# Every fourth copy of the transposed probabilities moved from ScalarE to VectorE, in the first cross attention

**Profiler page.** How to read it: one execution, slowest core, us unless ns; L and a number is a source line. 1 busy time by engine, 2 the same in 40 slices (tenths; PEclk the granted TensorE clock), 3 DMA queues, 4 the chain that set the end, 5 groups by cost and what they waited for, 6 DMA issues and landing times. The chain is left out here.

```text
span 3104.1 us, 45196 instructions
## 1 busy us (share of the span) xinstructions
PE 2495.0 (80%) x12893; PEld 1565.3 (50%) x12895; DVE 1878.6 (61%) x3883; ACT 1599.8 (52%) x3547; POOL 914.6 (29%) x795
## 2 busy tenths in 40 slices
PE   4899999997999996666768937878579476889883
PEld 2466666654666664444444523333256233555552
DVE  4688888785888886888873156776433621223234
ACT  2577777665777772788881115656235200223231
POOL 0344444433444442100000021100212065444443
PEclk8899999998999997666668958999679677999996
DMA  1122221002221211910000000000100053778775
GB/s 65 45 58 41 62 51 39 14 15 62 62 62 29 61 28 44 346 48 1 1 1 32 0 19 1 1 1 1 24 1 1 1 190 105 164 166 178 169 165 127
DMA packets 127072, 192.71 MB, mean 62 GB/s; under 512 B 17552, under 2 KB 88208, under 8 KB 125584
## 3 DMA queue, kind: packets, MB, share of 16 engines
q1 hardware_dynamic: 83696, 134.71, 15.6%
q0 software_dynamic: 23616, 33.24, 6.0%
q10 hardware_dynamic: 19584, 22.57, 2.7%
HBM read 123.23 MB, written 67.25 MB: 61 GB/s over the span
## 5 line engine op out<-in xcount | busy, mean ns | idle before, releaser
L238 DVE SCALAR_TENSOR_TENSOR h_pre<-h_px,h_par,h_pre 128x510 f32<-128x510 f32 (+2 forms) x384 | 286.3, 746 | 134.8 <-ACT h_pre L679 114.7
L572 POOL TENSOR_TENSOR h_mix<-h_decay,cb 128x768 f32<-128x768 f32 x128 | 235.2, 1837 | 422.1 <-ACT h_decay L660 422.1
L2834 POOL DMA_INDIRECT moe_sums<-ex_y,ex_sidx x132 | 205.5, 1557 | 246.2 <-DVE ex_y L3013 222.7
L604 PE MATMUL h_px<-x_cols,h_w 128*128 128x512 f32 x512 | 246.4, 604 | 21.4 <-DMA h_d<-d_skip 21.4
L609 PE MATMUL h_pz<-x_cols,h_w 128*128 128x512 f32 x512 | 243.9, 599 | 8.7 <-DVE h_gate L718 8.7
L639 PE MATMUL h_po<-h_wo,h_h 128*128 128x256 f32 x1024 | 241.7, 380 | 3.2 <-issue 3.2
L691 ACT ACTIVATE h_xt<-h_pxt,h_sel 128x128 f32<-128x128 f32 x512 | 146.3, 368 | 149.0 <-PE h_pxt L628 149.0
L2886 PE MATMUL ex_pg<-ex_w,ex_xT 128*128 x528 | 195.1, 493 | 19.7 <-issue 6.0
L1248 ACT ACTIVATE xq_ex<-xq_ps,xq_nmax,xq_qs 128x512 f32<-128x512 f32 x256 | 205.2, 844 | 3.3 <-DVE xq_nmax L1304 3.2
L3003 DVE COPY ex_wt<-ex_xg 128x1 f32 x132 | 20.3, 154 | 296.4 <-DMA moe_sums<-ex_y,ex_sidx 272.8
L639 PEld LDWEIGHTS h_po<-h_wo,h_h 128*128 128x128 f32 x1024 | 184.9, 190 | 23.6 <-issue 3.6
(11 more groups left out here) (391 smaller groups left out, 5636.5 us busy)
## 6 DMA issues: line engine op xcount, KB each, us to landing
h_cumb<-cum_rows SPq DMA_DIRECT2D x32, 1024.0 KB, 8.8
moe_tiles<-blank SPq DMA_DIRECT2D x4, 6642.0 KB, 44.9
ex_w<-moe_w SPq DMA_DIRECT2D x64, 352.0 KB
ex_xg<-moe_tiles ACTq DMA_DIRECT2D x136, 162.0 KB, 2.6
ex_wd<-moe_wd SPq DMA_DIRECT2D x64, 176.0 KB
h_w<-w_xg SPq DMA_DIRECT2D x8, 1024.0 KB, 11.3
moe_sums<-blank SPq DMA_DIRECT2D x2, 2176.0 KB, 27.2
h_wo<-w_out SPq DMA_DIRECT2D x8, 512.0 KB, 11.2
```

The source lines that it names most:

```text
L238: ins = dve.scalar_tensor_tensor(out=out[:, :, back:S], in0=src[:, :, 0:S - back], scalar=par[:, at + CK - 1 - back:at + CK - back], in1=o ...
L572: pool.tensor_tensor(mix[j % 2][:], decay[j][:], cbj, ALU.mult).then_inc(matched, 1)
L604: mm = pe.matmul(px[j % 2][:].rearrange("p u l -> p (u l)"), w_in[s.pg][:, k, j, 0, :], r.xT[:, k, s.p * 2 * S:(s.p + 1) * 2 * S], start=( ...
L2834: pool.indirect_dma_start(out=r.sums[i % 2][:, :], out_offset=bass.IndirectOffsetOnAxis(ap=sidx[i][:, 0:1], axis=0), in_=y[i % 2][:], in_o ...
```

**Starting point.**

| what | us |
|---|---|
| time, median of 3 runs | 3107.14 (3105.52 to 3108.02) |
| the profiled execution, its time | 3105.98 |
| the profiled execution, its span in the trace | 3104.1 |
| first start and last start of the copy of the transposed probabilities | 1254.5 and 1624.9 |
| VectorE, 1300 to 1600: maximum, rounding, scaling of the maximum (busy) | 124.6, 71.6, 34.3 |
| VectorE, 1300 to 1600: all its other operations (busy, summed) | 28.6 |
| ScalarE, 1300 to 1600: exponentials, copies of the probabilities (busy) | 163.6, 109.4 |

**Task.**

```python
q = (x @ Wq + bq).reshape(1, B * N, H, hd)
...
q = _fq_sym(q, axis=-1)
k = _fq_sym(k, axis=-1)
v = _fq_sym(v, axis=2)
attn = jnp.einsum('bhqd,bhkd->bhqk', q, k)
attn = jax.nn.softmax(attn.astype(jnp.float32), axis=-1)
attn = _fq_unsigned(attn, axis=-1)
out = jnp.einsum('bhqk,bhkd->bhqd', attn, v)
out = jnp.transpose(out, (0, 2, 1, 3)).reshape(B, N, C)
return out @ Wp + bp
```

**Change tried.** VectorE makes the copy of the items whose running number leaves 3 when divided by 4 (four of each batch), ScalarE makes the others. The semaphore that counted the copies becomes two, one for each engine. VectorE's copy is the first thing it does in a slot.

```diff
-        pkept = sem("pkept")
+        akept = sem("akept")
+        vkept = sem("vkept")
...
+        def by_vector(n):
+            return n % 4 == 3
+
+        def kept(eng, n):
+
+            if n >= 0:
+                if by_vector(n):
+                    eng.wait_ge(vkept, n // 4 + 1)
+                else:
+                    eng.wait_ge(akept, n + 1 - (n + 1) // 4)
...
             def turn_pr(s, d):
                 pe.wait_ge(rounded, s * ND + d + 1)
-                after(pe, pkept, s * ND + d - 1)
+                kept(pe, s * ND + d - 2)
...
             def mix(s, d):
                 u, h2 = divmod(d, XH2)
-                pe.wait_ge(pkept, s * ND + d + 1)
+                kept(pe, s * ND + d)
...
             def keep(s, d):
                 act.wait_ge(pturned, s * ND + d + 1)
                 after(act, mixed, s * ND + d - 1)
-                act.activation(prT[d % 2][:], pa[d % 2][:], ACT.Copy).then_inc(pkept, 1)
+                act.activation(prT[d % 2][:], pa[d % 2][:], ACT.Copy).then_inc(akept, 1)
...
                 for d in range(ND):
-                    if (s := due(turn, m, KEEP + d)) is not None:
+                    if (s := due(turn, m, KEEP + d)) is not None and not by_vector(s * ND + d):
                         keep(s, d)
...
+            def keep(s, d):
+                dve.wait_ge(pturned, s * ND + d + 1)
+                after(dve, mixed, s * ND + d - 1)
+                dve.tensor_copy(prT[d % 2][:], pa[d % 2][:]).then_inc(vkept, 1)
+
             for turn, m in slots():
+                for d in range(ND):
+                    if (s := due(turn, m, KEEP + d)) is not None and by_vector(s * ND + d):
+                        keep(s, d)
                 for d in range(ND):
                     if (s := due(turn, m, TOP + d)) is not None:
                         maxed(s, d)
```

**Forecast.** VectorE was taken as the new bound in place of ScalarE: 43.0 us of work plus 6 us of waits, 49 us a batch against 46.3, eight times 2.7 or about 21 us more. Forecast 3128 us, between 3106 and 3144.

**Effect.** Slower: a run takes 0.73% more time than it did.

The change made the kernel slower: 3129.37 us (median of 4 runs, 3125.39 to 3135.44) against 3107.58 us (median of 4 runs, 3105.52 to 3108.18). The ratio is 1.0073, with a 95% interval of 1.0054 to 1.0092. The profiled execution took 3135.44 us, with a span of 3133.6 us.

A forecast was written before the change was run, and what follows sets the result against it.

The forecast's parts named there:

- the total: Whole kernel: 3128 us forecast, between 3106 and 3144; faster 0.13, within 0.2% 0.14, slower 0.73.
- the stage: First to last copy of the transposed probabilities, 370 us in eight batches of 16 items; forecast to grow about 21 us.
- the copy is cheap on VectorE: VectorE's four moved copies a batch: 0.68 us each from PSUM, 2.7 us a batch.
- VectorE would stand still at the head of its slot: Copy right behind the rounding waits for TensorE's transposes (1.06 us): about 1.1, 0.5, 0.5 and some 4 us a batch.
- The price of the waits: VectorE's new waits, 6 us a batch, on 43.0 us of work: 2.7 us a batch longer, about 21 us in all.
- together 43.0 + 6 = 49 us a batch against 46.3: VectorE's work with the copies plus new waits, as new bound, against the present batch: eight times 2.7, about 21 us.
- The 46.3 us: Present batch of 16 items: the 370 us between first and last copy, over eight batches; ScalarE sets the pace.
- The work of 43.0: VectorE's work a batch: items 35.8 us and other operations about 4.5 us make 40.3 us; 43.0 us with the copies.
- item 15 carries most of it: Item 15's transposes lie behind the next query projection on TensorE; VectorE would stop some 4 us there.
- strongest way to the other side: New waits only replace idle time of ScalarE and VectorE; kernel ends near 3080 us; faster given 0.13.
- the 3.6 us a batch: ScalarE's issue time saved by losing four copies of about 0.91 us a batch.

**Why the prediction was right about the total and too small about the stage.**

**The main cause.** The slowdown comes from VectorE waiting for TensorE at a place where ScalarE depends on VectorE's next step. In 300 us of the stage VectorE stood idle 33.6 us ahead of 22 copies, waiting for their transposes, and ScalarE's waiting for maxima ahead of its exponentials went from 0.4 to 57.4 us. With the copy moved behind the rounding of its slot, the same 32 copies on VectorE cost nothing: 0.9987 times the kernel before (0.9968 to 1.0006), against 1.0073 for the change. With the wait put alone into the kernel before, and no work added, the stage grew by 20.9 us; with 0.69 us of work alone at the same places, by 8.8 us; the change itself lengthened it by 37.3 us. The two are not parts of the 37.3 us that must add up to it: in both, ScalarE still makes all its copies, and with the wait alone it waited only 9.8 us ahead of its exponentials. How much of the change's loss is wait and how much is work stays open; that the wait weighs more is what they show.

**That the copy is cheap on VectorE: right.** The prediction took 0.68 us from a copy of the same shape; it measured 0.69 us. The Trainium skill, "VectorE: DVE Perf Modes", section "Why PSUM operands drop a tier", says that a source in PSUM limits VectorE to two elements a cycle for bf16 and to one for f32. This trace agrees: 1024 bf16 elements a partition took 0.69 us out of PSUM, as long as 512 f32 elements in the second cross attention (0.69 us).

**That VectorE would stand still at the head of its slot: right, also in size.** The prediction put its waits for the transposes at 1.1, 0.5, 0.5 and some 4 us a batch, about 6 together. Two batches of the trace after show 0.59, 0.53, 1.30 and 4.75 us, and 0.60, none, 0.88 and 4.07 us for items 3, 7, 11 and 15; over 300 us it was 33.6 us, or 5.9 us a batch. The Trainium skill, "Perfetto Trace Analysis", section "Tensor Engine Instruction (MATMUL, LD_WEIGHTS)", says that VectorE and ScalarE take their instructions strictly in order. The trace agrees: a maximum whose scores were ready at 1399.91 us began at 1404.65 us, behind the copy that had waited 4.07 us.

**The price of the waits: too small.** The step that failed is "together 43.0 + 6 = 49 us a batch against 46.3": VectorE's work and its new waits, with VectorE as the new bound. It gives 2.7 us a batch and 21 us in all; the stage grew by 37.3 us, 4.7 us a batch over all eight and 5.2 us over the steady ones (47.9 us to 53.1 us, from item 15's copy in the first batch to that in the sixth). The 46.3 us is a mean that takes in the shorter last batches; against the steady 47.9 us the same sum would have given 1.1 us. The sum treated VectorE as an engine that, once it is the bound, has no other idle time. It kept some: 13.9 us ahead of the maximum, 8.7 us ahead of the rounding and 7.1 us ahead of scaling the maximum in 300 us, 5.3 us a batch. The work of 43.0, the waits of 5.9 and these 5.3 make 54.2 us, near the measured 53.1. All its idle time was 51.6 us in 300 us before, 8.2 us a batch, and 64.2 us after, 11.4 us a batch: of the 5.9 us of new waits only some 2.8 us took the place of old idle time. The engines take turns on an item: a maximum that is late makes the exponential late, and that makes the rounding late. Neither VectorE nor ScalarE is then busy throughout, and an added wait is only in part taken out of their slack. With four copies on VectorE in slots where it had no query, normalising or adding work, the batch still grew by 3.3 us.

**That item 15 carries most of it: wrong.** The prediction gave this item, the last of a batch, 4 of the 6 us of waits. With item 15 alone on VectorE, a batch grew by 2.1 us; with items 3, 7 and 11 alone, by 3.2 us. ScalarE had already stood 3.05 us behind the same query projection, so the long wait partly took the place of an old one: with item 15 alone on VectorE, ScalarE's waits ahead of copies fell from 33.7 to 17.2 us in 300 us. The short waits had no such old wait to replace: the trace before shows no wait of ScalarE ahead of its copies of items 3, 7 and 11.

**That the total was met is partly luck.** 3128 us was forecast and 3129.37 us measured, but the stage gave 37.3 us in the profiled executions and the median total only 22 us. Of the 15.5 us between them, 7.8 us were a shorter rest of the kernel in the profiled execution, 6.4 us of it in a stretch that the change does not touch and that varies from one execution to the next. The remaining 7.7 us lie between the profiled executions and the medians: after, 3135.44 us against 3129.37 us; before, 3105.98 us against 3107.58 us. Where in the kernel the other executions differed was not traced.

**The prediction's strongest way to the other side** was that the new waits only replace idle time that was there, with the 3.6 us a batch coming off ScalarE for a time near 3080 us. Even the order with a third of those waits (11.6 us in 300 us) did not give that: with the copy behind the rounding, a batch stayed at 47.8 us, and ScalarE's freed time came back as 18.5 us of waiting for maxima in 300 us. ScalarE was busy, but it was not the only thing that set the pace.

**What to carry to other kernels.**

When work moves to an engine with time to spare, ask what that engine's next instruction must wait for, and who waits for the instruction behind it: a cheap operation at the wrong place of an in-order engine can cost the wait for its input, and pass it on to everyone downstream. Put it behind the work that others need, where its input has had time to arrive; here that took the loss away (0.9987), but gained nothing. And where several engines hand one item around, the idle time of one engine pays for new waits only in part (here 2.8 of 5.9 us a batch): read the price from the item's way round, not from the busiest engine's sum.

**What the runs showed of the hardware that was not expected.**

The kernel before took 3107.58 us on the chip of the first comparison (3105.52 to 3108.18, 4 runs), and 3096.55 us (3084.31 to 3104.90, 19 runs) and 3098.32 us (3085.73 to 3108.17, 19 runs) on those of the experiments: 0.3 to 0.4% lower in the median and with a spread of over 20 us. Why is open.

ScalarE's records also became shorter when VectorE was given the copies: in 300 us the mean of an exponential was 845 ns before and 786 ns after, and that of its copy 1083 ns and 1031 ns, at the same shapes. ScalarE did not become faster by that. Where neither waits, the second exponential of an item starts 0.76 us after the first one both before and after; in the records before, an exponential can last 0.97 us and the next one still starts 0.76 us after it. With the wait alone on VectorE and all copies on ScalarE the means fell too, to 815 and 1060 ns. So a mean duration, and a busy time added up from it, can shrink without any gain in pace.
